# An LSTM cell's i*g product moved from VectorE to GpSimd

## The chip, the cores and the metric

The program runs on one core of one Trainium2 chip. Its time is the device time of one execution in microseconds (us); the figure quoted for a kernel is the median of several runs. All arithmetic here is 32-bit float.

## What is computed

The input x is 128 matrices of 128 nodes by 128 features, with one 128x128 adjacency matrix for all of them. Two layers follow one another, each normalised first and added back to its input:

```
h = relu(layernorm(x));  x = x + L0(h)     # spectral layer: eigenvectors U of the normalised Laplacian
h = relu(layernorm(x));  x = x + L1(h)     # two graph convolutions, then four small LSTMs
# L1: h = relu(adj @ (h @ Wg0 + bg0)); h = relu(adj @ (h @ Wg1 + bg1))
# for p = 1..4: windows of p successive nodes; LSTM over the p nodes of a window;
#   c = sigmoid(f)*c + sigmoid(i)*tanh(g);  h = sigmoid(o)*tanh(c)
#   the last h of a window replaces the window's last node
```

Four LSTMs with 1, 2, 3 and 4 steps make ten steps for each matrix. A first step has no earlier state: there c is i*g alone. Six of the steps have one, and there c = f*c + i*g.

## The kernel before

The first half of the execution finds the eigenvectors (VectorE is at work nearly throughout, and GpSimd runs a small QR iteration beside it) and does the spectral layer. The second layer is done in 8 rounds; a round holds 16 matrices as 4 streams of 4 matrices. Each stream goes through four stages of graph convolution (`MIX`, `LIN`, `ZED`, `CONV`) and then eleven LSTM cells (`CELLS`): for p = 1 two halves of 64 nodes, then p = 2, 3, 4 with their steps j = 0, 1, .... A cell works on tiles of 128 partitions by T = 4 * (windows) elements: T is 256 for p = 1 and 2, 168 for p = 3, and 128 for p = 4. Cells with j > 0 are called recurrent here; a round has 6 for each stream, 24 in all: 4 with T = 256, 8 with T = 168 and 12 with T = 128.

Every engine walks through the same written list, `ORDER`: in each slot streams 0 and 1 do stage n and then streams 2 and 3 do stage n - 1. Each engine takes its work strictly in that order, and counting semaphores join the engines. For a recurrent cell of one stream:

1. TensorE (line 764 and on) makes the four gates in PSUM: 8 products of 128x128 weights with T columns. It starts after `tanh_ready` of the cell before (the input parts, line 778) and needs `hidden_ready` of it for the recurrent parts (line 783).
2. ScalarE (line 528) reads i, g and f out of PSUM through sigmoid and tanh and then raises `acts_ready`. After it comes the tanh of c of the *previous* cell in the list (line 536), then gate o.
3. VectorE in `cell` (line 1402): i*g (line 1410), f*c (line 1411), a wait until both are written, their sum (line 1413), which raises `cell_ready`. Only then does it do `hidden` of the *previous* cell in the list: h = o * tanh(c), line 1422 within a window, line 1424 at a window's end. This raises `hidden_ready`.
4. In a stream's last stage TensorE turns the result back (line 739) and VectorE adds it to x.

A cell with j = 0 has 3 gate products rather than 8, and one VectorE product (line 1407), so TensorE goes through it in less than half of the time.

GpSimd has nothing to do in the second layer before the change, but for one power (line 411): when VectorE has the variance of the last round's 16 matrices (line 1033, in round 0), GpSimd raises it to the power 1/2 and signals `last_dev`, and VectorE's `inverse` waits for this at (`CELL` + 6, stream 3) of round 0.

Of the kernel before, what the change touches and what calls it, by code (L numbers as in the profile page):

```python
# [6 lines left out]
ALU = mybir.AluOpType  # L7
# [3 lines left out]
N = 128  # L11
# [14 lines left out]
BATCH, D = 128, 128  # L26
GB = 4
STREAMS = 4
ROUNDS = BATCH // (GB * STREAMS)
# [5 lines left out]
HALF = GW // 2  # L35
# [3 lines left out]
FIRST = (ROUNDS - 1) * STREAMS * GB  # L39

CELLS = [(1, 0, 0, N // 2), (1, 0, N // 2, N // 2)] + [(p, j, 0, N // p) for p in range(2, SKIPS + 1) for j in range(p)]
# [18 lines left out]
def build(nc, t_in, out):  # L60
    with ExitStack() as ctx:
        def sb(name, shape, dt=F32):
            return ctx.enter_context(nc.sbuf_tensor(name, shape, dt))

        def sem(name):
            return ctx.enter_context(nc.semaphore(name))
# [42 lines left out]
        ln = sb("ln", [N, 4, BATCH])  # L109
# [24 lines left out]
        last_dev = sem("last_dev")  # L134
        ln_var = sem("ln_var")
# [13 lines left out]
        gates_ready, acts_ready, cell_part, cell_ready = map(per_stream, ("gates", "acts", "cellp", "cell"))  # L149
        tanh_ready, hidden_ready, turned_ready, sum_ready = map(per_stream, ("tanh", "hidden", "turned", "sum"))  # L150

        bn_done = sem("bn_done")
        PARTS = sum(2 for _, j, _, _ in CELLS if j)
        MIX, LIN, ZED, CONV, CELL = range(5)
        TURN = CELL + len(CELLS)
        ORDER = [(n, i) for slot in range(1, TURN + 2) for pair, n in (((0, 1), slot), ((2, 3), slot - 1)) for i in pair]
        NORM_AT = [c for c, (_, j, _, _) in enumerate(CELLS) if j][:GB]
        adj_in = sem("adj_in")
        consts = sem("consts")
# [61 lines left out]
        gI, gF, gG, gO, cS, HS, tS, hS = ([pieces[STREAMS * c + i] for i in range(STREAMS)] for c in range(8))  # L221
# [71 lines left out]
        def _(pool):  # L293
# [20 lines left out]
            S = lambda i, n=1: sg[:, i:i + n]  # L314
            PAR, NEG1, HALF, P_, OG = 0, 2, 4, 14, 18
# [12 lines left out]
            with nc.gpsimd.Fori(0, QR_SWEEPS) as k:  # L328
# [56 lines left out]
                for w in (1, 2, 4, 8):  # L385
                    n_lift = go(TT(lift[:, w:LEAF], now[:, w:LEAF], y16[:, 0:LEAF - w], ALU.mult))
                    if w < 8:
# [19 lines left out]
                op(TT(d16[:, LEAF - 1:LEAF], SIG, gam[:, LEAF - 1:LEAF], ALU.add))  # L407
                assert q.n == QR_PER, q.n
            nc.gpsimd.tensor_copy(S(PAR), S(PAR)).then_inc(leaf_sign, 1)
            pool.wait_ge(ln_var, 3)  # L410
            nc.gpsimd.tensor_tensor(ln[:, 2, FIRST:BATCH], ln[:, 1, FIRST:BATCH],
                                    S(HALF).to_broadcast([N, BATCH - FIRST]), ALU.pow).then_inc(last_dev, 1)

        @block.scalar
        def _(act):
# [104 lines left out]
            def gates(it, c, i, qs):  # L520

                p, j, _, nw = CELLS[c]
                T = GB * nw
                for q in qs:
                    if q == GATE_F and j == 0:
                        continue
                    at = (p - 1) * 4 + q
                    last = nc.scalar.activation(gate_out[q][i][:, 0:T], gate(i, q, T),  # L528
                                                ACT.Tanh if q == GATE_G else ACT.Sigmoid, bias=bias[:, at:at + 1])
                if q == GATE_F:  # L530
                    last.then_inc(acts_ready[i], 1)
# [288 lines left out]
        def _(dve):  # L820
            t = Tally(v_)
            V = nc.vector
# [13 lines left out]
            def S(i, n=1):  # L836
                return sc[:, i:i + n]
# [564 lines left out]
            def cell(it, c, i):  # L1402
                p, j, _, nw = CELLS[c]
                T = GB * nw
                dve.wait_ge(acts_ready[i], it * len(CELLS) + c + 1)
                if j == 0:
                    V.tensor_tensor(cS[i][:, 0:T], gI[i][:, 0:T], gG[i][:, 0:T], ALU.mult).then_inc(cell_ready[i], 1)  # L1407
                    return
                parts = it * PARTS + sum(2 for _, jj, _, _ in CELLS[:c] if jj)
                V.tensor_tensor(gI[i][:, 0:T], gI[i][:, 0:T], gG[i][:, 0:T], ALU.mult).then_inc(cell_part[i], 1)  # L1410
                V.tensor_tensor(gF[i][:, 0:T], gF[i][:, 0:T], cS[i][:, 0:T], ALU.mult).then_inc(cell_part[i], 1)
                dve.wait_ge(cell_part[i], parts + 2)
                V.tensor_tensor(cS[i][:, 0:T], gI[i][:, 0:T], gF[i][:, 0:T], ALU.add).then_inc(cell_ready[i], 1)  # L1413
# [34 lines left out]
            def second_layer(it, more, extra=None):  # L1448

                waiting = None  # L1450
                for n, i in ORDER:
                    if n == MIX:
                        keep_mix(it, i)
                    elif n == LIN:
                        dve.wait_ge(lin_ready[i], it + 1)
                        V.tensor_tensor(batches(linS[i]), batches(bank[i][2]),
                                        G0[:].unsqueeze(1).to_broadcast([N, GB, N]), ALU.add).then_inc(lin_kept[i], 1)
                    elif n == ZED:
                        dve.wait_ge(z_ready[i], it + 1)
                        V.tensor_tensor(batches(zS[i]), batches(bank[i][3]),  # L1460
                                        bg1B[:].unsqueeze(1).to_broadcast([N, GB, D]), ALU.add).then_inc(z_kept[i], 1)
                    elif CELL <= n < TURN:
                        cell(it, n - CELL, i)
                    elif n == TURN:
                        residual(it, i)
                    elif n > TURN and more:
                        keep_mix(it + 1, i)
                    if waiting:
                        hidden(it, *waiting)
                        waiting = None  # L1470
                    if CELL <= n < TURN:
                        waiting = (n - CELL, i)
                    if extra:
                        extra(n, i)
# [30 lines left out]
```

## Time and profile before

| | |
|---|---|
| median of 3 runs | 1539.92 us (1539.84 to 1540.45) |
| profiled execution | 1543.1 us, of it the span that the profile shows 1541.4 us |
| second layer in the span | from about 768 us to 1541 us, a round takes 95.5 us |
| busy over the span | TensorE 1202.5 us, VectorE 1130.8, ScalarE 795.0, GpSimd 495.6 |
| in the second layer's window 1112.0 to 1207.5 us | TensorE 94.26 of 95.50 us, ScalarE 73.47, VectorE 51.13, GpSimd 0 |

The profiled execution is 3.2 us above the median. In rows of the trace PE is TensorE's matmul, PEld its weight load, DVE VectorE, ACT ScalarE and POOL GpSimd; L1410 is line 1410 of the kernel. A row of the timeline has start and length in us, engine, line, operation, output tile<-input tiles, shapes and, in brackets, how long the engine was idle before and whom it had waited for. Successive records of one line can be merged (x4). Records of successive VectorE instructions without a wait between them overlap a little, since the next starts to read before the last has finished to write.

### The profile page before, as it was taken

Reading aid. Unit: us, or ns where it says so; the run is one execution under the profiler, and the core shown is the slowest. Engines: PE = TensorE matmul, PEld = TensorE weight load, DVE = VectorE, ACT = ScalarE, POOL = GpSimd, SP = SyncE. Lnnn points to the kernel's source line nnn. Section 1 sums busy time; section 2 is a strip of 40 time slices with the busy share of each in tenths; the row PEclk is TensorE's granted clock in tenths of the full one; section 3 lists DMA queues with packets and bytes.
Section 4 is the critical chain, followed back from the end, with each engine's and each line's share of the span. In section 5 each row is a group of like instructions: output and inputs, shape, how many; then the busy total and the mean of one; then the engine's idle time right before and its main releaser. Section 6 shows DMA issues by size and latency. Waiting matters only on the chain.

```text
span 1541.4 us, 26140 instructions
## 1 busy us (share of the span) xinstructions
PE 1202.5 (78%) x7121; PEld 1074.2 (70%) x7121; DVE 1130.8 (73%) x6077; ACT 795.0 (52%) x2572; POOL 495.6 (32%) x1426
## 2 busy tenths in 40 slices
PE   5667777777626500079899999999999999999998
PEld 4556666666515400068689889898998989989897
DVE  8999999999999999968756545555555554645545
ACT  1222222222319800012378688786877868778676
POOL 0288888888888888800000000000000000000000
PEclk9999999999959955569999999999999999999999
DMA  9300000000000000002100000000000000000000
GB/s 268 74 1 0 1 1 1 1 1 1 1 1 1 1 0 1 0 28 86 52 1 1 28 0 14 14 0 27 0 14 14 0 27 0 19 8 0 28 1 28
DMA packets 43625, 28.76 MB, mean 19 GB/s; under 512 B 1520, under 2 KB 39440, under 8 KB 43536
## 3 DMA queue, kind: packets, MB, share of 16 engines
q1 hardware_dynamic: 43536, 27.81, 6.6%
q8 instruction: 27, 0.44, 0.1%
q14 instruction: 62, 0.51, 0.1%
HBM read 19.42 MB, written 8.39 MB: 18 GB/s over the span
## 4 chain that ended last, share of the span: by engine, by line
PE 56%; DVE 38%; issue 3%; ACT 3%; ACTq 0%; DVEq 0%
PE bank L788 13%; PE bank L778 9%; PE bank L783 7%; PE bank L791 7%; PE bank L597 6%; DVE PV L1188 5%; DVE RC L1182 4%; DVE PV L1118 2%; DVE wB L931 2%; PE bank L710 2%; PE bank L718 2%; PE bank L752 2%; PE bank L760 2%; PE bank L746 2%; DVE sc L941 2%
## 5 line engine op out<-in xcount | busy, mean ns | idle before, releaser
L788 PE MATMUL bank<-spare,wT 128*128 128x256 f32 (+2 forms) x1408 | 311.3, 321 | 0.0
L528 ACT ACTIVATE PV<-bank,bias 128x256 f32<-128x256 f32 (+2 forms) x704 | 304.1, 435 | 0.0
L528 ACT ACTIVATE BIG<-bank,bias 128x128 f32<-128x128 f32 (+2 forms) x544 | 227.6, 418 | 118.2 <-PE bank L791 101.9
L788 PEld LDWEIGHTS bank<-spare,wT 128*128 128x128 f32 x1408 | 234.8, 191 | 13.2
L778 PE MATMUL bank<-spare,wT 128*128 128x128 f32 (+2 forms) x1088 | 228.1, 320 | 4.4 <-DVE spare L1424 2.9
L1410 DVE TENSOR_TENSOR BIG<-BIG,PV 128x128 f32<-128x128 f32 (+2 forms) x192 | 63.0, 328 | 209.8 <-ACT BIG L528 209.7
L778 PEld LDWEIGHTS bank<-spare,wT 128*128 128x128 f32 x1088 | 168.7, 190 | 22.9 <-DVE spare L1424 9.5
L791 PE MATMUL bank<-spare,wT 128*128 128x128 f32 (+2 forms) x768 | 169.7, 303 | 0.0
L423 ACT ACTIVATE sc<-bank 128x1 f32<-128x1 f32 x127 | 21.7, 171 | 262.9 <-PE bank L592 262.9
L592 PE MATMUL bank<-ident 128*128 128x2 f32 x254 | 74.3, 362 | 93.2 <-DVE ident L947 92.1
L783 PE MATMUL bank<-spare,wT 128*128 128x128 f32 (+2 forms) x768 | 141.5, 307 | 3.6 <-DVE spare L1422 1.4
L380 POOL TENSOR_TENSOR leaf<-leaf 128x1 f32<-128x1 f32 x240 | 134.4, 560 | 20.0
L536 ACT ACTIVATE spare<-spare 128x256 f32<-128x256 f32 (+2 forms) x352 | 134.4, 382 | 6.9 <-DVE spare L1413 6.9
L592 PEld LDWEIGHTS bank<-ident 128*128 128x128 f32 x254 | 63.6, 311 | 104.2 <-DVE ident L947 102.8
L1407 DVE TENSOR_TENSOR spare<-BIG,PV 128x256 f32<-128x256 f32 (+2 forms) x160 | 60.8, 380 | 97.0 <-ACT PV L528 97.0
L791 PEld LDWEIGHTS bank<-spare,wT 128*128 128x128 f32 x768 | 125.2, 191 | 3.3
L783 PEld LDWEIGHTS bank<-spare,wT 128*128 128x128 f32 x768 | 113.8, 191 | 13.8 <-DVE spare L1422 10.5
L378 POOL TENSOR_SCALAR leaf<-leaf 128x1 f32<-128x1 f32 x240 | 93.8, 391 | 23.4
L597 PE MATMUL bank<-A,UC 128*128 128x127 f32 (+63 forms) x254 | 87.5, 442 | 15.7 <-DVE UC L911 4.8
L584 PE MATMUL bank<-ones,sc 128*128 128x1 f32 x2 | 0.6, 347 | 120.5 <-DVE sc L1248 120.5
L597 PEld LDWEIGHTS bank<-A,UC 128*128 128x128 f32 x254 | 63.6, 311 | 39.3 <-DVE UC L911 39.3
L1188 DVE SCALAR_TENSOR_TENSOR PV<-RC,m,PV 128x4 f32<-128x4 f32 x508 | 90.5, 220 | 0.0
(393 smaller groups left out, 2769.4 us busy)
## 6 DMA issues: line engine op xcount, KB each, us to landing
spare<-in_x SPq DMA_DIRECT2D x32, 256.0 KB, 3.8
out<-X SPq DMA_DIRECT2D x32, 256.0 KB, 2.4
spare<-in_L_gnn_Wih SPq DMA_DIRECT2D x4, 256.0 KB, 5.1
spare<-in_L_gnn_Whh SPq DMA_DIRECT2D x4, 256.0 KB, 5.1
W<-in_L_gnn_W SPq DMA_DIRECT2D x2, 64.0 KB, 2.5
Wg<-in_L_gnn_Wg SPq DMA_DIRECT2D x2, 64.0 KB, 2.3
adj<-in_adj SPq DMA_DIRECT2D x1, 64.0 KB, 1.9
X<-in_x SPq DMA_DIRECT2D x4, 0.5 KB, 17.2
```

Of the source, the lines that this page charges most:

```text
L378: op(TS(am[:, i + 1:i + 2], rho[:, i:i + 1], ne16[:, i:i + 1], am[:, i + 1:i + 2], ALU.mult, ALU.add))
L380: op(TT(rho[:, i + 1:i + 2], am[:, i + 1:i + 2], neg16[:, 0:1], ALU.pow))
L528: last = nc.scalar.activation(gate_out[q][i][:, 0:T], gate(i, q, T), ACT.Tanh if q == GATE_G else ACT.Sigmoid, bias=bias[:, at:at + 1])
L536: nc.scalar.activation(tS[i][:, 0:T], cS[i][:, 0:T], ACT.Tanh).then_inc(tanh_ready[i], 1)
L592: nc.tensor.matmul(banks[7][:, 0:2], x_wide, ident[:, t:N + 1:N - t], start=True, stop=True).then_inc(s_ready, 1)
L597: nc.tensor.matmul(banks[1][:, live(k)], u_c.to_broadcast([N, N]), A[:, live(k)], start=True, stop=True).then_inc(pb_ready, 1)
L778: last = nc.tensor.matmul(gate(i, q, T), wT[:, 0, p - 1, q * D:(q + 1) * D], xt, start=True, stop=(j == 0))
L783: last = nc.tensor.matmul(gate(i, q, T), wT[:, 1, p - 1, q * D:(q + 1) * D], hS[i][:, 0:T], start=False, stop=True)
L788: last = nc.tensor.matmul(gate(i, q, T), wT[:, 0, p - 1, q * D:(q + 1) * D], xt, start=True, stop=(j == 0))
L791: last = nc.tensor.matmul(gate(i, q, T), wT[:, 1, p - 1, q * D:(q + 1) * D], hS[i][:, 0:T], start=False, stop=True)
L1188: s.did(V.scalar_tensor_tensor(out=nx, in0=RC[:, last + lane:last + lane + live], scalar=M[2][:, row:row + 1], in1=nx, op0=ALU.mult, op1=A ...
L1410: V.tensor_tensor(gI[i][:, 0:T], gI[i][:, 0:T], gG[i][:, 0:T], ALU.mult).then_inc(cell_part[i], 1)
```

## The change

GpSimd gets a loop over all 8 rounds and the whole order of work. For every recurrent cell it waits for the three gates (`acts_ready`), multiplies i by g in place and raises `cell_part`. VectorE's i*g is taken out: it goes from `acts_ready` straight to f*c, and then waits for `cell_part` to have both increments as before. The products of cells with j = 0 stay on VectorE. GpSimd's one power (line 411 of the kernel before) is moved to after the i*g product of (`CELL` + 5, stream 3) in round 0.

```diff
             nc.gpsimd.tensor_copy(S(PAR), S(PAR)).then_inc(leaf_sign, 1)
-            pool.wait_ge(ln_var, 3)
-            nc.gpsimd.tensor_tensor(ln[:, 2, FIRST:BATCH], ln[:, 1, FIRST:BATCH],
-                                    S(HALF).to_broadcast([N, BATCH - FIRST]), ALU.pow).then_inc(last_dev, 1)
+
+            for it in range(ROUNDS):
+                for n, i in ORDER:
+                    if not CELL <= n < TURN or CELLS[n - CELL][1] == 0:
+                        continue
+                    T = GB * CELLS[n - CELL][3]
+                    pool.wait_ge(acts_ready[i], it * len(CELLS) + n - CELL + 1)
+                    nc.gpsimd.tensor_tensor(gI[i][:, 0:T], gI[i][:, 0:T], gG[i][:, 0:T], ALU.mult).then_inc(cell_part[i], 1)
+                    if it == 0 and (n, i) == (CELL + 5, 3):
+                        pool.wait_ge(ln_var, 3)
+                        nc.gpsimd.tensor_tensor(ln[:, 2, FIRST:BATCH], ln[:, 1, FIRST:BATCH],
+                                                S(HALF).to_broadcast([N, BATCH - FIRST]), ALU.pow).then_inc(last_dev, 1)
...
                 parts = it * PARTS + sum(2 for _, jj, _, _ in CELLS[:c] if jj)
-                V.tensor_tensor(gI[i][:, 0:T], gI[i][:, 0:T], gG[i][:, 0:T], ALU.mult).then_inc(cell_part[i], 1)
                 V.tensor_tensor(gF[i][:, 0:T], gF[i][:, 0:T], cS[i][:, 0:T], ALU.mult).then_inc(cell_part[i], 1)
                 dve.wait_ge(cell_part[i], parts + 2)
                 V.tensor_tensor(cS[i][:, 0:T], gI[i][:, 0:T], gF[i][:, 0:T], ALU.add).then_inc(cell_ready[i], 1)
```

## Rows read from the trace of the kernel before

**Rows 1.** The page's busy times: us, share of the span, instructions.
```profile
PE 1202.5 (78%) x7121; PEld 1074.2 (70%) x7121; DVE 1130.8 (73%) x6077; ACT 795.0 (52%) x2572; POOL 495.6 (32%) x1426
```

**Rows 2.** Busy times in one round's window: us per engine, granted clock, DMA.
```profile
1112.00:1207.50 95.50, 94.26 (x626) 86.25 (x625) 51.13 (x153) 73.47 (x226) 0.00 (x0) 1.00 0.04 11
```

**Rows 3.** Waits of TensorE's weight loads in the second layer: total us, times, longest.
```profile
PEld bank L783 <- DVE spare L1422: 10.5, 31, 0.4
PEld bank L778 <- DVE spare L1424: 9.5, 18, 0.7
PEld bank L739 <- DVE spare L1424: 7.0, 15, 2.2
```

**Rows 4.** Timeline around a late hidden state, T = 168.
```profile
1121.08 0.33 DVE L1410 TENSOR_TENSOR BIG<-BIG,PV 128x168 f32<-128x168 f32 x1 [1.09 <-ACT BIG L528]
...
1121.70 0.33 DVE L1413 TENSOR_TENSOR spare<-BIG 128x168 f32<-128x168 f32 x1
1121.95 0.33 DVE L1422 TENSOR_TENSOR spare<-PV,spare 128x168 f32<-128x168 f32 x1
1122.33 0.58 PEld L783 LDWEIGHTS bank<-spare,wT 128*128 128x128 f32 x4 [0.41 <-DVE spare L1422]
```

**Rows 5.** Timeline of VectorE, T = 128.
```profile
1131.11 0.29 DVE L1410 TENSOR_TENSOR BIG<-BIG,PV 128x128 f32<-128x128 f32 x1 [0.72 <-ACT BIG L528]
...
1131.64 0.29 DVE L1413 TENSOR_TENSOR spare<-BIG 128x128 f32<-128x128 f32 x1
```

**Rows 6.** Timeline of VectorE, T = 256.
```profile
1189.23 0.42 DVE L1410 TENSOR_TENSOR BIG<-BIG,PV 128x256 f32<-128x256 f32 x1 [1.90 <-ACT BIG L528]
...
1190.03 0.42 DVE L1413 TENSOR_TENSOR spare<-BIG 128x256 f32<-128x256 f32 x1
```

**Rows 7.** Timeline in the body of the p = 3 cells.
```profile
1114.86 0.33 DVE L1413 TENSOR_TENSOR spare<-BIG 128x168 f32<-128x168 f32 x1
1116.37 0.35 ACT L536 ACTIVATE spare<-spare 128x168 f32<-128x168 f32 x1
1117.39 0.33 DVE L1424 TENSOR_TENSOR spare<-PV,spare 128x168 f32<-128x168 f32 x1
1119.73 0.33 PEld L778 LDWEIGHTS bank<-spare,wT 128*128 128x128 f32 x2
```

**Rows 8.** GpSimd's groups by shape: busy us, mean ns, idle before.
```profile
L356 POOL TENSOR_TENSOR leaf<-leaf 128x24 f32<-128x24 f32 x1 | 0.2, 233 | 0.1
L356 POOL TENSOR_TENSOR leaf<-leaf 128x3 f32<-128x3 f32 x1 | 0.2, 193 | 0.1
L297 POOL TENSOR_SCALAR_AFFINE_SELECT ident<-ones 128x128 f32<-128x128 f32 x1 | 0.3, 292 | 0.1
```

**Rows 9.** Timeline of GpSimd and VectorE side by side in the first half.
```profile
454.72 0.34 POOL L378 TENSOR_SCALAR leaf<-leaf 128x1 f32<-128x1 f32 x1
...
455.46 2.29 DVE L1099 TENSOR_TENSOR PV<-dB,XG 128x2048 f32<-128x2048 f32 x1
455.80 2.17 POOL L378 TENSOR_SCALAR leaf<-leaf 128x1 f32<-128x1 f32 x1
...
644.45 1.20 DVE L1208 TENSOR_TENSOR BIG<-EV,RC 128x254 f32<-128x254 f32 x2
...
645.14 0.60 POOL L388 TENSOR_TENSOR leaf<-leaf 128x15 f32<-128x15 f32 x1
```

**Rows 10.** Timeline around GpSimd's power in round 0.
```profile
827.46 0.17 DVE L1033 TENSOR_SCALAR ln<-ln 128x16 f32<-128x16 f32 x1
...
827.72 2.97 POOL L411 TENSOR_TENSOR ln<-ln,leaf 128x16 f32<-128x16 f32 x1 [172.87 <-DVE ln L1033]
...
827.83 0.34 DVE L1411 TENSOR_TENSOR BIG<-BIG,spare 128x168 f32<-128x168 f32 x1
```

**Rows 11.** Timeline of VectorE: cell (5, stream 3) in round 0; (6, stream 2) later.
```profile
834.42 0.33 DVE L1410 TENSOR_TENSOR BIG<-BIG,PV 128x168 f32<-128x168 f32 x1 [1.09 <-ACT BIG L528]
...
1125.36 0.33 DVE L1410 TENSOR_TENSOR BIG<-BIG,PV 128x168 f32<-128x168 f32 x1 [1.36 <-ACT BIG L528]
```

## The prediction

> **What bounds the kernel now.** I read the page's busy times first [rows 1]: VectorE's 73% looks like a load worth taking away, but that is an average over two halves. The change touches only the second layer, so I asked for the busy times of one round there [rows 2]: TensorE works 94.26 of 95.50 us at the full granted clock of 1.00 (2.4 GHz), VectorE 51.13. VectorE is idle for nearly half of that stage, so the time that it saves is worth nothing in itself. What can count is the chain from the gates to the hidden state, and only where TensorE waits for it.
>
> Where it waits is in the list of waits [rows 3]. The weight loads stand idle for VectorE's hidden states at line 783 (31 times), 778 (18) and 739 (15). Looked up on the timeline, a round has these places: the third step of p = 3 (line 783, T = 168, for streams 0 and 2), the third step of p = 4 for stream 0 and the fourth for stream 2 (line 783, T = 128), the turning back of streams 2 and 3 (line 739, T = 128, one shift for its two waits), and the first step of p = 3 (line 778, T = 256, once). The other wait at line 778 belongs to p = 1, which has no recurrent cell. These are six a round, 48 in all: 16 with T = 168, 24 with T = 128, 8 with T = 256. They come where cells with three gate products stand in the list beside recurrent ones, so that TensorE is through sooner. One of them is [rows 4]: the weights of line 783 load at 1122.33 after 0.41 us idle, since the hidden state (line 1422) ended at 1122.28; that stood in VectorE's queue right behind the next cell's sum (1121.70). So whatever moves the sum of such a cell moves TensorE by as much.
>
> Elsewhere there is room. In the body of p = 3 the sum ends at 1115.19 and the tanh that needs it starts at 1116.37 because ScalarE comes to it then; the hidden state of 1117.39 ends 2.01 us before the weight load that needs it at 1119.73 [rows 7]. A shift of some tenths vanishes there.
>
> **The change part by part.** *Removed:* i*g on VectorE. Measured from the start of i*g, the sum started after 0.62 us at T = 168 (1121.08 to 1121.70) [rows 4], 0.53 at T = 128 [rows 5] and 0.80 at T = 256 [rows 6]. Without it f*c starts in its place, that is at 0, and takes about 0.33, 0.285 and 0.42 us (same shapes, same rows). If GpSimd were done by then, the sum could start some 0.25 us earlier.
>
> *Added:* 192 products on GpSimd, none of that size in the trace. Its product of 128x24 takes 233 ns and that of 128x3 193 [rows 8]: 1.9 ns an element. Carried on, 233 + 104 x 1.9 = 431 ns at T = 128, 507 at 168, 675 at 256. It starts about 0.09 us after its releaser (the power at 827.72 after line 1033's end at 827.63 [rows 10]); VectorE starts 0.03 us after the gate, so GpSimd starts 0.06 after VectorE. Handing back to VectorE I take as 0.05.
>
> *Beside each other:* both read two operands from SBUF at once, and here the trace speaks. A one-element GpSimd instruction of 0.34 us took 2.17 us when VectorE ran a product of 128x2048: it started at 455.80, and ended at 457.97, 0.22 us after VectorE's end at 457.75 [rows 9]. A GpSimd product of 15 elements beside two VectorE products of 254 ended at 645.74, 0.09 us after the second one's end at 645.65 [rows 9]. So GpSimd's reading waits until VectorE's has ended, while its own start-up goes on meanwhile. With f*c always first by 0.06 us, the product ends at f*c's end + 0.08 us + 1.9 ns for each element above 15: 0.295 us at T = 128, 0.37 at 168, 0.54 at 256. The sum then starts at
>
> - T = 128: 0.285 + 0.295 + 0.05 = 0.63, against 0.53: 0.10 us later
> - T = 168: 0.33 + 0.37 + 0.05 = 0.75, against 0.62: 0.13 later
> - T = 256: 0.42 + 0.54 + 0.05 = 1.01, against 0.80: 0.21 later
>
> On the path: 24 x 0.10 + 16 x 0.13 + 8 x 0.21 = 2.4 + 2.1 + 1.7 = 6.2 us. The other 144 sums are hidden by the room above.
>
> The Trainium skill (SBUF — State Buffer, Who interferes with whom) says that a VectorE instruction with two SBUF inputs and a GpSimd instruction that reads SBUF contend for one read interface, and that whoever comes first has it for the whole instruction. The 2.17 us agree with the first half; the second half is not borne out by GpSimd's power, which lasted 2.97 us while VectorE's two-input product of 827.83 took its usual 0.34 [rows 10]. The skill (GPSIMD Engine Reference, Performance versus the Vector engine) gives 4497 ns for a sum of 2048 elements; from that figure and the 24-element row I estimate 2.1 ns an element, by which the sum would be 7.6 us rather than 6.2.
>
> *Bounds of the product:* from below, GpSimd's one-input pass over 128x128 took 292 ns [rows 8], which with the 193 ns at 3 elements is 0.8 ns an element: 292, 324 and 393 ns. From above, the product pays its full length after f*c: 431, 507, 675 ns. I take the middle, since the row of 15 elements shows the start-up hidden, and the growth is from two-input rows.
>
> *The wait:* VectorE already waited for `cell_part`; now it waits for another engine. Behind it queue the sum and the previous cell's hidden state, for which ScalarE's tanh and TensorE wait. That is the shift counted above. GpSimd's own queue holds only further products, a cell apart (1.8 us or more), so none waits for another.
>
> *Moved:* the power, from as soon as the variance is there to after the i*g of (`CELL` + 5, stream 3). That cell's product would start at about 834.5 in round 0 [rows 11] and end near 835.1; the power then lasts to 838.2. The next product in GpSimd's queue, (`CELL` + 6, stream 2), is due 4.28 us after the last (1121.08 to 1125.36 in a later round [rows 4, 11]), at 838.7. VectorE's `inverse` comes later still. So it costs nothing; with its 0.5 us of cover gone it would cost some tenths, once. No DMA and no PSUM is touched; TensorE's clock has no reason to change.
>
> Sum against the profiled execution: span 1541.4 us and 1.7 us around it, which stay, make 1543.1; with 6.2 it is 1549.3 us. That execution is 3.2 us above the median of 1539.9, so the median becomes 1546.1.
>
> **The rivals.**
> *No contention at this size:* GpSimd reads between VectorE's reads. The sum starts at 0.06 + product + 0.05 = 0.54, 0.62 and 0.79 us: within 0.02 of before everywhere, under 0.3 us in all; 1540 us. For it: short products of the QR beside VectorE mostly keep their 0.2 us. Against it: those have 1 to 24 elements, and the long rows show blocking.
>
> *Full serialisation:* nothing of the product's start-up overlaps, so the sum starts at f*c + product + 0.05: 0.77, 0.89, 1.15, which is 0.24, 0.27 and 0.345 later: 5.8 + 4.3 + 2.8 = 12.9 us; 1552.8. Should GpSimd get in first and f*c wait, add 0.06 each, 2.9 us more. For it: the 0.22 us after VectorE's end in the first of the two cases. Against it: 0.09 in the second.
>
> *Faster:* GpSimd streams like its one-input pass and beside f*c. The sum starts at 0.40, 0.43, 0.50: 0.13, 0.185 and 0.30 earlier, 3.1 + 3.0 + 2.4 = 8.5 us gained; 1531.4. The waits of 0.27 to 0.70 us at the six places have room for it. It decides where the product is shorter than about 0.42, 0.51 and 0.69 us, counted from its start beside f*c. Against it: it needs two reads at the price of one, and no blocking.
>
> **How the numbers follow.** Forecast 0.46, no contention 0.24, full serialisation 0.18, faster 0.12. A measurement of this kernel tells 0.2%, about 3.1 us, from no change. The forecast's own range is 1542 to 1550, as its terms can be halved or grow by half; of its 0.46 about 0.40 lies above 1543.0. With serialisation and a little of the second case, slower has 0.60; the same 0.28; faster 0.12. The range 1538 to 1553.5 leaves out the faster case and the worse half of serialisation.
>
> **What would show it.** In the profile after: GpSimd rows of about 0.55 to 0.9 us for the product, longer than the extrapolation alone, ending 0.3 to 0.5 us after f*c; from f*c's start to the sum 0.63, 0.75, 1.01; VectorE waiting for GpSimd 192 times; the weight loads' idle time at lines 783, 778 and 739 up by some 6 us, the round from 95.5 to 96.3 us, and the rest of the round unchanged. It is wrong if f*c is stretched instead of the product, if the sum starts no later than before, if the product takes over 1 us, or if waits appear in the body of p = 3 and p = 4.

## The result and the profile after

| | before | after |
|---|---|---|
| median, us | 1539.92 (5 runs) | 1547.08 (5 runs) |
| ratio | | 1.0043, 95% interval 1.0029 to 1.0058 |
| profiled execution, its span, us | 1543.1, 1541.4 | 1547.4, 1545.7 |
| first product of the second layer starts at, us | 768.2 | 766.5 |
| from there to the end of the span, us | 773.2 | 779.2 |

The kernel became slower by 7.2 us in the medians. The two profiled executions differ by only 4.3 us, because the one of before reached the second layer 1.7 us later, in a part that the change leaves alone. The second layer by itself, which is where the change is, went from 773.2 to 779.2 us: 6.0 us.

The page's busy times and the round's window after the change, with columns as in [rows 1] and [rows 2]:

```profile
PE 1200.6 (78%) x7121; PEld 1072.6 (69%) x7121; DVE 1083.9 (70%) x5885; ACT 796.8 (52%) x2572; POOL 631.2 (41%) x1618
...
1112.90:1209.20 96.30, 94.28 (x627) 86.34 (x626) 45.44 (x128) 73.71 (x226) 16.12 (x24) 1.00 0.04 11
```

VectorE lost its 192 instructions, and in a round 5.7 us of busy time; TensorE's 94.28 us of work are unchanged, the round is longer. Taken from one weight load to the same one a round later, it went from 95.54 us (1122.33 to 1217.87) to 96.29 (1123.21 to 1219.50): 0.75 us, in 8 rounds 6.0.

The same place as in [rows 4], one with T = 128 and one with T = 256, on the timeline after. Line 1419 is f*c, 417 GpSimd's i*g, 1421 the sum, 1430 the hidden state, 792 the weight load for the recurrent parts:

```profile
1121.82 0.33 DVE L1419 TENSOR_TENSOR BIG<-BIG,spare 128x168 f32<-128x168 f32 x1 [0.93 <-ACT BIG L537]
1121.86 0.69 POOL L417 TENSOR_TENSOR BIG<-BIG,PV 128x168 f32<-128x168 f32 x1 [1.59 <-ACT BIG L537]
...
1122.58 0.33 DVE L1421 TENSOR_TENSOR spare<-BIG 128x168 f32<-128x168 f32 x1 [0.43 <-POOL BIG L417]
1122.83 0.33 DVE L1430 TENSOR_TENSOR spare<-PV,spare 128x168 f32<-128x168 f32 x1
1123.21 0.58 PEld L792 LDWEIGHTS bank<-spare,wT 128*128 128x128 f32 x4 [0.56 <-DVE spare L1430]
...
1132.00 0.29 DVE L1419 TENSOR_TENSOR BIG<-BIG,spare 128x128 f32<-128x128 f32 x1 [0.61 <-ACT BIG L537]
1132.04 0.56 POOL L417 TENSOR_TENSOR BIG<-BIG,PV 128x128 f32<-128x128 f32 x1 [1.22 <-ACT BIG L537]
1132.63 0.29 DVE L1421 TENSOR_TENSOR spare<-BIG 128x128 f32<-128x128 f32 x1 [0.35 <-POOL BIG L417]
...
1190.47 0.42 DVE L1419 TENSOR_TENSOR BIG<-BIG,spare 128x256 f32<-128x256 f32 x1 [1.65 <-ACT BIG L537]
1191.52 0.43 DVE L1421 TENSOR_TENSOR spare<-BIG 128x256 f32<-128x256 f32 x1 [0.62 <-POOL BIG L417]
```

Read it downwards: f*c and the product start 0.04 us apart; f*c ends at 1122.15, the product at 1122.55; VectorE stands idle for 0.43 us with `POOL BIG L417` as its releaser, where before it had work (i*g and f*c) and then 0.03 us; the sum starts 0.76 us after f*c rather than 0.62 after i*g; the hidden state behind it, and the weight load behind that, come later by as much: 0.56 us idle instead of 0.41.

The three sizes together, from the groups by shape (busy us, mean ns, idle before and its releaser), first GpSimd's product, then VectorE's sum:

```profile
L417 POOL TENSOR_TENSOR BIG<-BIG,PV 128x128 f32<-128x128 f32 x96 | 53.9, 561 | 147.3 <-ACT BIG L537 147.3
L417 POOL TENSOR_TENSOR BIG<-BIG,PV 128x168 f32<-128x168 f32 x64 | 44.0, 687 | 129.5 <-ACT BIG L537 129.5
L417 POOL TENSOR_TENSOR BIG<-BIG,PV 128x256 f32<-128x256 f32 x32 | 30.9, 967 | 469.2 <-ACT BIG L537 469.2
...
L1421 DVE TENSOR_TENSOR spare<-BIG 128x128 f32<-128x128 f32 x96 | 28.0, 292 | 33.1 <-POOL BIG L417 33.0
```

The idle time before the sums is new, and with 33 us at one size larger than the whole loss. Most of it cost nothing. What cost is in TensorE's waits, which answer to [rows 3] (total us, times, longest):

```profile
PEld bank L792 <- DVE spare L1430: 14.7, 31, 0.6
PEld bank L787 <- DVE spare L1432: 11.8, 18, 1.0
PEld bank L748 <- DVE spare L1432: 7.9, 15, 2.3
PEld bank L787 <- ACT spare L545: 3.3, 16, 0.3
```

The same places wait, equally often, for longer: 4.2 us more at line 792, 2.3 at 787 and 0.9 at 748, 7.4 us in all. The layer grew by 6.0, so 1.4 us came back elsewhere. They came back right behind the place with T = 256. These are TensorE's weight loads there and at the next place, first two before and then two after:

```profile
1190.84 0.30 PEld L778 LDWEIGHTS bank<-spare,wT 128*128 128x128 f32 x2 [0.70 <-DVE spare L1424]
1206.76 0.30 PEld L783 LDWEIGHTS bank<-spare,wT 128*128 128x128 f32 x2 [0.27 <-DVE spare L1422]
...
1192.33 0.30 PEld L787 LDWEIGHTS bank<-spare,wT 128*128 128x128 f32 x2 [0.95 <-DVE spare L1432]
1208.23 0.44 PEld L792 LDWEIGHTS bank<-spare,wT 128*128 128x128 f32 x3 [0.43 <-DVE spare L1430]
```

From one to the next it took 15.92 us before, 0.27 of them the second wait, and 15.90 after, 0.43 of them the wait. What lies between became 0.18 us shorter, in 8 rounds 1.4: most of it in the first load behind this place, which came 0.98 us after it before (at 1191.82) and 0.82 after the change (1193.15). The wait for ScalarE's tanh fell too, from 4.2 to 3.3 us, but the two streams turned back in front of it took longer by as much (eight loads in 1.19 us for 1.07), so that nothing was gained: from the load at 1132.19 to the one behind that tanh at 1147.47 it is 15.28 us, after the change 15.29 (1133.18 to 1148.47).

### The profile page after: what moved, and what is told of

Read it like the earlier page. It is cut to its first block, busy times and chain, and to the rows that moved or that the text cites. A ratio compares the mean times of both kernels' runs of the same rounds, so it can differ in the third digit from the quotient of the medians.

```text
span 1545.7 us, 26140 instructions
## 1 busy us (share of the span) xinstructions
PE 1200.6 (78%) x7121; PEld 1072.6 (69%) x7121; DVE 1083.9 (70%) x5885; ACT 796.8 (52%) x2572; POOL 631.2 (41%) x1618
## 4 chain that ended last, share of the span: by engine, by line
PE 55%; DVE 37%; ACT 3%; issue 3%; POOL 2%; ACTq 0%; DVEq 0%; POOLq 0%
PE bank L797 12%; PE bank L787 9%; PE bank L792 7%; PE bank L800 7%; PE bank L606 6%; DVE PV L1197 5%; DVE RC L1191 3%; DVE PV L1127 2%; DVE wB L940 2%; POOL BIG L417 2%; PE bank L719 2%; PE bank L727 2%; PE bank L761 2%; PE bank L769 2%; PE bank L755 2%
## 5 line engine op out<-in xcount | busy, mean ns | idle before, releaser
L417 POOL TENSOR_TENSOR BIG<-BIG,PV 128x128 f32<-128x128 f32 (+2 forms) x192 | 128.8, 671 | 746.0 <-ACT BIG L537 746.0
L1419 DVE TENSOR_TENSOR BIG<-BIG,spare 128x128 f32<-128x128 f32 (+2 forms) x192 | 63.0, 328 | 192.3 <-ACT BIG L537 192.2
L1421 DVE TENSOR_TENSOR spare<-BIG 128x128 f32<-128x128 f32 (+2 forms) x192 | 62.9, 328 | 80.3 <-POOL BIG L417 80.3
L378 POOL TENSOR_SCALAR leaf<-leaf 128x1 f32<-128x1 f32 x240 | 100.5, 419 | 23.4
```

The lines of the kernel that those rows point to most:

```text
L378: op(TS(am[:, i + 1:i + 2], rho[:, i:i + 1], ne16[:, i:i + 1], am[:, i + 1:i + 2], ALU.mult, ALU.add))
L417: nc.gpsimd.tensor_tensor(gI[i][:, 0:T], gI[i][:, 0:T], gG[i][:, 0:T], ALU.mult).then_inc(cell_part[i], 1)
```

## The experiments

Each ran beside the kernel before on its chip, with a median there of 1541.26 us for the first four and 1541.94 for the last two. "Second layer" is the profiled span from the layer's first product to the end, 773.2 us before and 779.2 after the change.

**Where the cost falls: six cells of 24.** Theory: only the sums at six places of a round count. Rival: every cell shared by two engines costs something. Two kernels with complementary sets:

```diff
+SITES = {(3, 1), (5, 1), (5, 3), (8, 1), (9, 3), (10, 3)}   # (cell, stream)
...
-                    pool.wait_ge(acts_ready[i], it * len(CELLS) + n - CELL + 1)
-                    nc.gpsimd.tensor_tensor(gI[i][:, 0:T], gI[i][:, 0:T], gG[i][:, 0:T], ALU.mult).then_inc(cell_part[i], 1)
+                    if (n - CELL, i) not in SITES:        # second kernel: in SITES
+                        pool.wait_ge(acts_ready[i], it * len(CELLS) + n - CELL + 1)
+                        nc.gpsimd.tensor_tensor(gI[i][:, 0:T], gI[i][:, 0:T], gG[i][:, 0:T], ALU.mult).then_inc(cell_part[i], 1)
...
+                if (c, i) in SITES:                       # second kernel: not in SITES
+                    V.tensor_tensor(gI[i][:, 0:T], gI[i][:, 0:T], gG[i][:, 0:T], ALU.mult).then_inc(cell_part[i], 1)
```

> The change, except that the six cells a round whose sum stands right before a late hidden state, (3,1), (5,1), (5,3), (8,1), (9,3) and (10,3) as (cell, stream), keep i*g on VectorE; 18 of 24 products stay on GpSimd. Theory (the cost is the later sum at these six places, 48 in all): all of it goes, 1540 us, within 1.5; the waits of the weight loads for VectorE are those of the kernel before. Rival (every cell that spans both engines costs something, wherever it stands): a quarter of the 7.2 us goes, 1545.3 us.

Measured: 1541.02 us, ratio 1.0000 (0.9991 to 1.0009); second layer 773.0 us.

> The reverse: GpSimd makes i*g for these six cells of a round alone, VectorE for the other 18. Theory of the six places: all of the cost stays, 1547 us, within 1.5, and each round as long as with the whole change. Rival (every such cell costs): a quarter of it, 1541.8 us.

Measured: 1548.01 us, ratio 1.0043 (1.0030 to 1.0057); second layer 779.2 us. GpSimd with 144 products costs nothing, with the other 48 it costs all. The waits of the first kernel, with 18 of 24 products on GpSimd, are those of [rows 3] again, within 0.3 us:

```profile
PEld bank L795 <- DVE spare L1435: 10.5, 31, 0.4
PEld bank L790 <- DVE spare L1437: 9.8, 18, 0.7
PEld bank L751 <- DVE spare L1437: 7.0, 15, 2.2
```

Its sums still waited for GpSimd, 0.34, 0.43 and 0.62 us each at T = 128, 168 and 256. So the place decides, not the wait. The rival is out: it wanted 1545.3 and 1541.8 us, on the scale of the 1539.92 us from before, that is ratios of 1.0035 and 1.0012, and both lie outside the intervals.

**Why the sum is later: the product beside f*c or the product itself.** The product's 561, 687 and 967 ns lie on a line of 3.2 ns an element, so it might just be that slow. First, f*c made to wait until the product is done:

```diff
+                dve.wait_ge(cell_part[i], parts + 1)
                 V.tensor_tensor(gF[i][:, 0:T], gF[i][:, 0:T], cS[i][:, 0:T], ALU.mult).then_inc(cell_part[i], 1)
```

> The change, with f*c made to wait until GpSimd's product is done, so that GpSimd reads with VectorE silent. Theory (GpSimd's product is held back while f*c reads): alone it is shorter than the 561, 687 and 967 ns at T = 128, 168 and 256 that it takes beside f*c, about 431, 507 and 675 by the extrapolation; f*c follows it, so that the sum is 0.32, 0.35 and 0.43 us later than in the kernel before, 16.7 us on the path, 1556.6 us. Rival (GpSimd's product is simply that long, 3.2 ns an element, and nothing blocks): 561, 687 and 967 ns as before, the sum 0.45, 0.53 and 0.72 later, 25 us, 1565 us.

Measured: 1561.57 us, ratio 1.0132 (1.0117 to 1.0148); second layer 792.9 us. Alone, the product is shorter (columns as above):

```profile
L417 POOL TENSOR_TENSOR BIG<-BIG,PV 128x128 f32<-128x128 f32 x96 | 43.8, 456 | 162.4 <-ACT BIG L537 162.4
L417 POOL TENSOR_TENSOR BIG<-BIG,PV 128x168 f32<-128x168 f32 x64 | 34.5, 540 | 144.3 <-ACT BIG L537 144.3
L417 POOL TENSOR_TENSOR BIG<-BIG,PV 128x256 f32<-128x256 f32 x32 | 23.2, 725 | 483.4 <-ACT BIG L537 483.4
```

That is 105, 147 and 242 ns less than beside f*c. The time of the whole kernel lies between the two expectations (1556.6 and 1565): the product alone is 25 to 50 ns longer than I had extrapolated, and the additional hand-over cost more than I gave it (1126.35 to 1126.45 us, 0.10 for 0.05). The durations tell the theories apart, the time alone would not have.

Second, both engines at once, but f*c with one operand in PSUM. This kernel leaves out the carried state c and so computes something else; only its times count:

```diff
-                V.tensor_tensor(gF[i][:, 0:T], gF[i][:, 0:T], cS[i][:, 0:T], ALU.mult).then_inc(cell_part[i], 1)
+                V.tensor_tensor(gF[i][:, 0:T], gF[i][:, 0:T], gate(i, GATE_I, T), ALU.mult).then_inc(cell_part[i], 1)
```

> The change, with f*c's second operand read from gate i's raw values in PSUM rather than c in SBUF (so the state c isn't carried on), which leaves VectorE one SBUF operand while GpSimd multiplies. Theory (two SBUF readings exclude each other): GpSimd's product falls to about 431, 507 and 675 ns, the sum starts 0.53, 0.60 and 0.77 us after f*c, as early as in the kernel before, 1540 us (1538 to 1542). Rival (the product is simply that long): 561, 687 and 967 ns stay, and 1547 us with them.

Measured: 1541.22 us, ratio 1.0001 (0.9992 to 1.0011); second layer 772.9 us. The product at T = 168 beside f*c:

```profile
1123.39 0.33 DVE L1419 TENSOR_TENSOR BIG<-BIG,bank 128x168 f32<-128x168 f32 x1 [1.36 <-ACT BIG L537]
1123.43 0.54 POOL L417 TENSOR_TENSOR BIG<-BIG,PV 128x168 f32<-128x168 f32 x1 [3.74 <-ACT BIG L537]
1124.01 0.33 DVE L1421 TENSOR_TENSOR spare<-BIG 128x168 f32<-128x168 f32 x1 [0.29 <-POOL BIG L417]
```

It starts 0.04 us after f*c as before, both run at the same time, and it takes 0.54 us as if alone; the sum starts after 0.62 us, as in [rows 4]. The means over all products are 455, 541 and 726 ns, against 456, 540 and 725 alone. The same instructions at the same times, with one SBUF operand fewer on VectorE, and the whole cost is gone: it is the two engines' SBUF readings that get in each other's way and make the sum late. That one waits for the other, and the two do not merely share, is read from the sizes: from one T to the next f*c gets longer by 40 and 92 ns (293, 333, 425), and what the product loses beside it by 42 and 95 (105, 147, 242), so each further ns of f*c costs it about a full ns. Without this the change is worth nothing either way, as the ratio of 1.0001 says.

**Taking the sum off the path.** If TensorE waits for the hidden state behind the sum, VectorE should do the hidden state first. The same order in both kernels:

```diff
                 V.tensor_tensor(gF[i][:, 0:T], gF[i][:, 0:T], cS[i][:, 0:T], ALU.mult).then_inc(cell_part[i], 1)
+                if before_sum:                 # (cell, stream) whose hidden state is still to be made
+                    hidden(it, *before_sum)
                 dve.wait_ge(cell_part[i], parts + 2)
                 V.tensor_tensor(cS[i][:, 0:T], gI[i][:, 0:T], gF[i][:, 0:T], ALU.add).then_inc(cell_ready[i], 1)
...
-                        cell(it, n - CELL, i)
+                        cell(it, n - CELL, i, waiting)
+                        if CELLS[n - CELL][1]:
+                            waiting = None
```

> The kernel before, with VectorE's order changed in recurrent cells: i*g, f*c, then the previous cell's hidden state, then the sum (before: sum, then hidden state). Theory (TensorE waits at six places a round for the hidden state that stands behind the sum): the hidden state comes about 0.32, 0.36 and 0.46 us earlier at T = 128, 168 and 256, the waits at the first five kinds of place (all but the turning back, where the sum's own chain is next) fall by 0.27, 0.36, 0.32, 0.32 and 0.46 us a round, 1.73 us in each of 8 rounds: 13.8 us, about 1526 us (1523 to 1531). Rival (the places wait for something older too, ScalarE's tanh or the gates): under 3 us gained, 1537 to 1541 us.

Measured, on the kernel before: 1530.03 us, ratio 0.9925 (0.9911 to 0.9938); second layer 760.9 us. Its waits:

```profile
PEld bank L778 <- DVE spare L1426: 9.6, 24, 0.9
PEld bank L739 <- DVE spare L1426: 5.3, 9, 1.9
PEld bank L778 <- ACT spare L536: 4.5, 16, 0.4
```

The 31 waits at line 783 with their 10.5 us are gone from the list. Those at line 778 stayed at 9.6 us: at the first step of p = 3 the wait of 0.70 us became two, 0.23 for the first stream and 0.57 for the second, whose own sum is now later. So nothing came of the 0.46 us a round expected there, 3.7 of the 13.8 us; the waits at line 739, from which I had expected nothing, fell from 7.0 to 5.3 us and made up for part. In all the second layer became 12.3 us shorter. The theory of the six places holds but for that one, and the kernel is faster than the one before and the changed one.

> The same order on top of the change: GpSimd makes i*g, VectorE f*c, then the previous cell's hidden state, then the sum. Theory: the hidden state no longer stands behind GpSimd's product, so the change's cost of 7 us goes, and as i*g is not ahead of it either it comes as early as with VectorE's own or 0.1 us earlier: 1523.5 us, between 1521 and 1528. It meets GpSimd's product, which is held back by two VectorE readings rather than one, so the sum comes at about 1.1 us, inside the room. Rival (GpSimd gets its reading in between and holds up the hidden state for its 0.4 to 0.7 us): the hidden state comes 0.15 us earlier than in the kernel before or not at all, 1534 to 1540 us.

Measured, on the changed kernel: 1531.92 us, ratio 0.9935 (0.9922 to 0.9949); second layer 764.0 us. Between the two reordered kernels 1.9 us of the change's cost are left, but of the 16 us that I expected below the kernel before (1539.9 to 1523.5) 10 came. A cell with T = 168:

```profile
1111.46 0.33 DVE L1419 TENSOR_TENSOR BIG<-BIG,spare 128x168 f32<-128x168 f32 x1 [1.11 <-ACT BIG L537]
1111.51 0.69 POOL L417 TENSOR_TENSOR BIG<-BIG,PV 128x168 f32<-128x168 f32 x1 [1.59 <-ACT BIG L537]
...
1111.71 0.67 DVE L1434 TENSOR_TENSOR spare<-PV,spare 128x168 f32<-128x168 f32 x1
...
1112.31 0.32 DVE L1423 TENSOR_TENSOR spare<-BIG 128x168 f32<-128x168 f32 x1
```

The hidden state, 0.33 us long in the kernel before, takes 0.67: it ends 0.18 us after GpSimd's product, whose length (0.69) is the same as beside f*c alone. So GpSimd's reading comes in behind f*c and ahead of the hidden state, and then VectorE is the one that is held. The rival's mechanism was the right one, its price too high: 1531.9 lies outside both ranges. I had expected GpSimd to be held by both of VectorE's readings; it came in between them.

## Why the prediction was right

- *The bound and the places.* TensorE, waiting at six places a round for a hidden state that stands behind a sum: shown by the two complementary kernels, 1.0000 and 1.0043; by the reordered one for all of them but the one with T = 256, where the wait only moved to the other stream.
- *How GpSimd's product goes.* I chose the case in which GpSimd's start-up runs beside f*c and its reading after it. Measured from f*c's start the sum came after 0.64, 0.77 and 1.05 us at T = 128, 168 and 256 (medians over all cells), where 0.63, 0.75 and 1.01 were forecast. That the engines' SBUF readings exclude each other is shown by the PSUM operand and the sizes. Of the sizes, the growth was a little low: 725 - 456 over 128 elements is 2.1 ns an element, not 1.9 from the rows of 3 and 24 elements [rows 8]; the Trainium skill's figure (GPSIMD Engine Reference, Performance versus the Vector engine), from which I had estimated 2.1, is borne out. The row of 15 elements gave 0.09 us after VectorE's end [rows 9], of which the formula used 0.08. The hand-over was 0.03 us rather than 0.05, which made up for part. So at T = 256 the product ended 0.59 us after f*c and lasted 0.97, a little beyond the 0.3 to 0.5 and 0.55 to 0.9 named as signs. f*c itself was not stretched: 293, 333 and 425 ns, where VectorE's own i*g took 292, 333 and 425 in the first kernel of the experiments.
- *The sum.* 6.2 us forecast; the second layer grew by 6.0, the medians by 7.2 with an interval that holds both. That 6.2 lies so near 6.0 is in part luck. The shifts were larger: with medians of 0.53, 0.61 and 0.80 us before they are 0.11, 0.16 and 0.25, which gives 24 x 0.11 + 16 x 0.16 + 8 x 0.25 = 7.2 (with 2.1 ns an element I had 7.6), and TensorE's waits grew by 7.4. And 1.4 us came back behind the place with T = 256, which I had not counted.
- *The moved power.* It cost nothing, as forecast: it ran from 833.50 for 2.92 us, and the next product began 0.86 us after it, when its gates were there.
- *Rivals.* No contention is excluded by the product's 561 ns beside f*c and 456 alone. Full serialisation is excluded too: the product grew by 105 ns beside a f*c of 0.29 us. Faster would have needed a product of some 0.42 us at T = 128, beside f*c; even alone it takes 0.46.

## What to carry to other kernels

Work taken off an engine that is idle half of the stage is worth only what it does to the chain behind it: find the places where the bound engine waits, and ask of each new instruction whether it stands ahead of what is waited for there. An elementwise product shared between VectorE and GpSimd did not run in two halves side by side here, where both read two operands from SBUF; either engine can be the one that is held. Here the order of VectorE's own queue was worth 0.75%, more than the whole question of who multiplies.

## What was not expected of the hardware

VectorE can be held by GpSimd too. In the changed kernel one small product of VectorE's met the start of a GpSimd product and took 0.47 us; the operation in its place took 0.18 us in the kernel before (line 1040, 842.57 us):

```profile
841.25 0.46 POOL L417 TENSOR_TENSOR BIG<-BIG,PV 128x128 f32<-128x128 f32 x1 [0.99 <-ACT BIG L537]
841.26 0.47 DVE L1049 TENSOR_TENSOR ln<-ln 128x16 f32<-128x16 f32 x1
```

Nor does VectorE seem to need two SBUF operands for that. In the changed kernel with the hidden state first, a multiply-add of one SBUF tensor with two constants took 0.46 us; the same operation took 0.17 in the kernel before (line 1033 [rows 10]):

```profile
825.84 0.54 POOL L417 TENSOR_TENSOR BIG<-BIG,PV 128x168 f32<-128x168 f32 x1 [3.32 <-ACT BIG L537]
825.95 0.46 DVE L1042 TENSOR_SCALAR ln<-ln 128x16 f32<-128x16 f32 x1
```

The other one of its kind there (line 1050) took 0.43 us beside a product, also for 0.17. These are two cases, and no run takes them apart.

And the held engine loses less than the other's instruction lasts: GpSimd lost 105, 147 and 242 ns to f*c's of 293, 333 and 425 ns. The difference is 188, 186 and 183 ns, nearly the same each time and close to the 193 ns of GpSimd's product of 3 elements [rows 8]. I read it as the product's start-up, which goes on meanwhile; no run shows the start-up by itself.
